# The low part of the next batch's x: subtracted on DVE instead of Pool

**Profile.** How to read it: one execution, slowest core, us unless ns; L and a number is a source line. 1 busy time by engine, 2 the same in 40 slices (tenths; PEclk the granted TensorE clock), 3 DMA queues, 4 the chain that set the end, 5 groups by cost and what they waited for, 6 DMA issues and landing times. The chain is left out here.

```text
span 1970.9 us, 40002 instructions
## 1 busy us (share of the span) xinstructions
PE 1904.9 (97%) x15232; PEld 1632.5 (83%) x15232; DVE 1565.6 (79%) x2149; ACT 1420.3 (72%) x2793; POOL 1215.7 (62%) x850
## 2 busy tenths in 40 slices
PE   6999999999999999999999999999999999999992
PEld 2799999998998899998999999988999999874440
DVE  5777777788877778778877777788888878858788
ACT  5777777777777777778777777777777777653335
POOL 4556555667855555567755656678655555649941
PEclk7899999999999999999999999999999999999996
DMA  6111111111211111013111110122011101236009
GB/s 215 41 51 60 54 40 35 32 64 57 71 51 59 62 41 32 30 59 107 54 62 58 34 30 30 32 85 64 31 31 32 32 32 73 86 120 239 1 39 388
DMA packets 58287, 133.67 MB, mean 68 GB/s; under 512 B 9328, under 2 KB 9328, under 8 KB 57584
## 3 DMA queue, kind: packets, MB, share of 16 engines
q1 hardware_dynamic: 58096, 131.10, 19.4%
HBM read 84.48 MB, written 33.62 MB: 60 GB/s over the span
## 5 line engine op out<-in xcount | busy, mean ns | idle before, releaser
L760 POOL CAST Ph<-P 128x1024 fp32r<-128x1024 f32 x496 | 725.2, 1462 | 625.4 <-ACT P L518 625.4
L610 DVE TENSOR_REDUCE nb<-scw 128x1 f32<-128x512 f32 (+1 forms) x988 | 680.6, 690 | 287.7 <-PE scw L408 283.2
L529 ACT ACTIVATE scw<-scw,nb 128x512 f32<-128x512 f32 (+1 forms) x988 | 655.7, 664 | 315.8 <-DVE nb L610 315.6
L426 PE MATMUL accb<-Ph,xh 64*128 64x512 f32 x2048 | 807.2, 394 | 1.4 <-ACT tb L539 1.3
L426 PE MATMUL acct<-Ph,xh 64*128 64x512 f32 x2048 | 804.7, 393 | 0.0
L426 PE MATMUL accb<-Ph,xl 64*128 64x512 f32 x2048 | 800.5, 391 | 0.0
L426 PE MATMUL acct<-Ph,xl 64*128 64x512 f32 x2048 | 796.3, 389 | 0.0
L620 DVE TENSOR_TENSOR Pl<-P,Ph 128x1024 fp32r<-128x1024 f32 x512 | 664.5, 1298 | 27.3 <-ACT Ph L523 15.9
L426 PE MATMUL acct<-Pl,xh 64*128 64x512 f32 x2048 | 635.7, 390 | 0.0
L426 PE MATMUL accb<-Pl,xh 64*128 64x512 f32 x2048 | 632.2, 388 | 0.0
L518 ACT ACTIVATE P<-ee 128x1024 f32<-128x1024 f32 x512 | 526.1, 1028 | 82.5 <-PE ee L399 67.0
(11 more groups left out here) (172 smaller groups left out, 1389.9 us busy)
## 6 DMA issues: line engine op xcount, KB each, us to landing
wk<-xt SPq DMA_DIRECT2D x32, 512.0 KB, 3.7
xres<-x SPq DMA_DIRECT2D x32, 512.0 KB, 3.8
x<-xres SPq DMA_DIRECT2D x32, 512.0 KB, 2.8
xr<-x SPq DMA_DIRECT2D x24, 512.0 KB, 8.7
out<-xr SPq DMA_DIRECT2D x24, 512.0 KB, 4.6
R<-rd SPq DMA_DIRECT2D x32, 256.0 KB, 3.1
xn<-x SPq DMA_DIRECT2D x16, 512.0 KB, 12.4
T<-xn SPq DMA_DIRECT2D x64, 100.0 KB
```

The costliest lines, as they stand in the source:

```text
L426: return pe.matmul(to[:, :], w[rows, g * GM + k, c * 128:(c + 1) * 128], p[rows, s, k * QC:(k + 1) * QC], start=g == 0 and i == 0, stop=g ...
L529: nc.scalar.activation(to, to, ACT.Exp, bias=nb[:, t % 2, w:w + 1], accum_out=bsum[:, t % 2, w:w + 1]).then_inc(bsum_done, 1)
L610: nc.vector.tensor_reduce(nb[:, t % 2, w:w + 1], of, AX.X, ALU.max, negate=True).then_inc(nmax_done, 1)
L760: nc.gpsimd.tensor_copy(Ph[:, e % RP, :], P[:, e % 2, :]).then_inc(ph_done, 1)
```

**Starting point.**

| | before |
|---|---|
| time of the profiled execution | 1972.71 us |
| its span in the trace | 1970.9 us |
| PE busy | 1904.9 us (97%) |
| DVE busy | 1565.6 us (79%) |
| ACT busy | 1420.3 us (72%) |
| POOL busy | 1215.7 us (62%) |

**Task.**

```python
def _L0_conv_ref(x, w1, b1):
    B, C, H, W = x.shape
    N = H * W
    xf = x.reshape(B, C, N)
    f = jnp.einsum('kc,bcn->bkn', w1, xf) + b1[None, :, None]     # 16 rows
    energy = jnp.einsum('bkn,bkm->bnm', f, f)
    attention = jax.nn.softmax(energy, axis=-1)
    out = jnp.einsum('bcm,bnm->bcn', xf, attention).reshape(B, C, H, W)
    return x + out * 0.1

def _L1_conv_ref(x, weights, gamma, beta):
    a = _binary_act(x)                 # the sign of x
    bw = _binarize_weights(weights)    # alpha * the sign of the weights
    y = conv3x3(a, bw)
    ...                                # batch normalization of y: yhat
    return yhat * gamma[None, :, None, None] + beta[None, :, None, None] + x
```

**Patch.** The function that subtracts is added to DVE, which calls it in the step in which Pool called it, behind the second maximum and the row statistics of that step. Pool's call inside the steps goes; its calls for batch 0 stay, and so the test for batch 0 goes.

```diff
         @block.vector
+            def lower_x(h):
+                m, p = divmod(h, 2)
+                k = h % (2 * XG)
+                tiles = slice(2 * k, 2 * k + 2)
+                dve.wait_ge(xh_done, h + 1)
+                nc.vector.tensor_tensor(xl[:, tiles, :], landed[m % XB][:, 2 * p:2 * p + 2, :],
+                                        xh[:, tiles, :].bitcast(F32), ALU.subtract).then_inc(xl_done, 1)
...
                 if g == 10 and 0 <= t + 1 < NT:
                     row_sum(t + 1)
+                h = split_at(*divmod(n - 1, G))
+                if h is not None:
+                    lower_x(h)
                 if projected(t, g) is not None:
                     split_f(projected(t, g))
...
         @block.gpsimd
             def lower_x(h):
...
-                if m < XG:
-                    pool.wait_ge(xt_in[m % XB], 16 * (m // XB + 1))
-                    nc.gpsimd.tensor_copy(xh[:, tiles, :], landed[m % XB][:, 2 * p:2 * p + 2, :]).then_inc(xh_done, 1)
+                pool.wait_ge(xt_in[m % XB], 16 * (m // XB + 1))
+                nc.gpsimd.tensor_copy(xh[:, tiles, :], landed[m % XB][:, 2 * p:2 * p + 2, :]).then_inc(xh_done, 1)
                 pool.wait_ge(xh_done, h + 1)
...
                 if part in (3, 5):
                     add_x(t - 1, part // 5)
-                h = split_at(*divmod(n - 1, G))
-                if h is not None:
-                    lower_x(h)
```

**Outcome.** New time over old: 0.9951, so close to no change.

The changed kernel takes 1963.62 us, the median of five runs (1963.21 to 1964.55), against 1973.58 us for the kernel before in the runs beside it (1971.92 to 1973.88). The ratio is 0.9951, with an interval of 0.9938 to 0.9964: faster by about 9.7 us (the two medians lie 10.0 apart). Its profiled execution took 1964.32 us, its span is 1962.4 us.

What follows compares the result with a forecast made beforehand. TensorE was taken to bound the kernel around the borders as elsewhere. Half of the 4 to 9 us put on three borders, some 4 us, was to come back: 1972.6 - 4 = 1968.6 us, range 1964.5 to 1973.5.

Steps and rivals of the forecast that it cites:

- TensorE is held up at the borders through DVE and Pool: At the borders, Pool's subtract was said to lengthen a Pl on DVE by 0.91 us where they meet, delaying TensorE's products.
- The cost of the borders: TensorE's loss at the first border, 1.3 us by idle time or 3.1 by records; 4 to 9 us for three.
- half of it would come back: Of the 4 to 9 us that three borders cost, half was expected back, some 4 us.
- The balance for DVE: Per subtract moved to DVE at the borders: 0.61 us added, 0.91 spared on the Pl, so -0.30 us each.
- All of the Pl's excess, 45 us: Pl's mean over the span, 0.09 us above 1.21, times 512; about what 48 meetings of 0.91 (44 us) would make.
- The way to a slower kernel: 0.61 us overfills DVE's 0.58 idle, maxima come late, about 0.1 us in 48 steps: 1977 us; slower by over 0.2%, 0.14.

**Why the time fell, and why by more than forecast.**

The main cause: at the borders Pool and DVE got in each other's way. (A border is the two tiles, 32 steps, in which the next batch's x is split; in each step Pool rounds the exponentials P to Ph, and DVE makes Pl = P - Ph.) Pool's subtract and DVE's Pl subtraction, both reading two SBUF operands, do not run together; whichever starts first holds the other. In the kernel before 33 Pl began while a subtract ran, and each of them ended 1.08 or 1.09 us after the subtract had ended; a Pl alone takes 1.21. With the 48 subtracts on Pool the 32 steps at the first border took 108.77 us; with fills that held Pool longer but read nothing, in their place, 104.08. So it was not Pool's time. With the subtracts on DVE the steps took 105.50, and the three borders together 317.3 us in place of 326.4: 9.1 us, where the two spans lie 8.5 apart, so the gain is made at the borders. There the same subtract takes as little as 0.65 us of the turns, against 1.29 on Pool, and it stands in DVE's own queue, so that it cannot itself meet a Pl.

How the turns cost is to be seen in the timeline of the kernel before, at a crowded place of the first border (start us, duration us, engine, operation, idle before). DVE:

```profile
477.37 1.60 DVE L620 TENSOR_TENSOR Pl<-P,Ph 128x1024 fp32r<-128x1024 f32 x1
...
481.14 2.30 DVE L620 TENSOR_TENSOR Pl<-P,Ph 128x1024 fp32r<-128x1024 f32 x1 [0.46 <-POOL Ph L760]
483.36 1.27 DVE L610 TENSOR_REDUCE nb<-scw 128x1 f32<-128x512 f32 x2
484.56 2.11 DVE L620 TENSOR_TENSOR Pl<-P,Ph 128x1024 fp32r<-128x1024 f32 x1
```

Pool in the same stretch:

```profile
476.59 1.29 POOL L770 TENSOR_TENSOR tb<-tb,tc 128x512 f32<-128x512 f32 x1
477.85 2.27 POOL L753 TENSOR_TENSOR xl<-wk,xh 128x512 fp32r<-128x512 f32 x1
480.06 1.04 POOL L760 CAST Ph<-P 128x1024 fp32r<-128x1024 f32 x1
481.06 1.29 POOL L775 TENSOR_TENSOR xres<-tb,xres 128x512 f32<-128x512 f32 x1
482.30 2.03 POOL L760 CAST Ph<-P 128x1024 fp32r<-128x1024 f32 x1
484.30 1.28 POOL L753 TENSOR_TENSOR xl<-wk,xh 128x512 fp32r<-128x512 f32 x1
```

Each one waits for the other. The subtract begins at 477.85, is held until the Pl ends at 478.97 and so takes 2.27 us. The rounding Ph comes out only at 481.10, and DVE idles for it. Then Pool's next operation holds the Pl (2.30), the Pl holds the next rounding (2.03 in place of 1.04), and the next subtract holds the next Pl (2.11). The next maxima stand behind those Pl: the first of two runs at 483.36, in one record with the second. That is how the turns reach the other engines: the step between the exponentials here takes 4.47 us before and 3.24 after. Three such steps (4.72, 4.47 and 5.13 us before; 3.51, 3.24 and 3.61 with DVE subtracting one column of 256) hold 3.96 of the 4.68 us that the subtract cost at the first border. In the first two Pool has another operation beside the subtract, as in the rows here; with only those operations cut to one column of 512, and every subtract left on Pool, they fell to 3.80 and 3.08 us and the 32 steps to 105.03, although 15 Pl began while a subtract ran, against 11 before. So it is not the single meeting that costs most, but the chain of them. The third, with two subtracts in a row, stayed at 5.15 us; on DVE it takes 4.11.

After the change the same place reads, on DVE:

```profile
474.79 0.92 DVE L628 TENSOR_TENSOR xl<-wk,xh 128x512 fp32r<-128x512 f32 x1
...
476.24 1.72 DVE L620 TENSOR_TENSOR Pl<-P,Ph 128x1024 fp32r<-128x1024 f32 x1
...
479.24 1.96 DVE L620 TENSOR_TENSOR Pl<-P,Ph 128x1024 fp32r<-128x1024 f32 x1
481.12 0.68 DVE L610 TENSOR_REDUCE nb<-scw 128x1 f32<-128x512 f32 x1
481.72 0.92 DVE L628 TENSOR_TENSOR xl<-wk,xh 128x512 fp32r<-128x512 f32 x1
482.56 0.68 DVE L610 TENSOR_REDUCE nb<-scw 128x1 f32<-128x512 f32 x1
483.16 1.21 DVE L620 TENSOR_TENSOR Pl<-P,Ph 128x1024 fp32r<-128x1024 f32 x1
```

And on Pool:

```profile
475.14 1.73 POOL L780 TENSOR_TENSOR tb<-tb,tc 128x512 f32<-128x512 f32 x1
476.82 2.03 POOL L770 CAST Ph<-P 128x1024 fp32r<-128x1024 f32 x1
478.82 1.29 POOL L785 TENSOR_TENSOR xres<-tb,xres 128x512 f32<-128x512 f32 x1
480.87 1.22 POOL L770 CAST Ph<-P 128x1024 fp32r<-128x1024 f32 x1 [0.76 <-ACT P L518]
484.11 1.17 POOL L770 CAST Ph<-P 128x1024 fp32r<-128x1024 f32 x1 [2.02 <-ACT P L518]
```

The second subtract begins while the rounding is still running (until 482.09), so it takes 0.92 us and not 0.65; the Pl behind it is undisturbed at 1.21, and Pool waits for ACT again.

Ahead of that the turns have not gone. The subtract at 474.79 holds Pool's next operation on the outputs (1.73 in place of 1.29), this holds the Pl (1.72), the Pl a rounding (2.03), and Pool's next operation the next Pl (1.96). So the subtract on DVE still reaches the Pl, by way of Pool. Of the 32 Pl at the first border 19 took over 1.3 us before; 9 did after, each of them begun while one of Pool's operations on the outputs ran; with DVE subtracting one column of 256 none did. The step in front of the one that fell from 4.47 to 3.24 us even grew with this, from 3.75 to 4.19: the two go from 8.22 to 7.43 us together.

Point by point:

- That TensorE is held up at the borders through DVE and Pool, by meetings of Pool's subtract and the Pl, was right, and so was the direction. With fills on Pool, which hold no Pl, the kernel took 1962.29 us against 1974.78.
- The cost of the borders was put at 1.3 to 3.1 us each, 4 to 9 in all, from TensorE's idle time and its missing records in 40 us of the first one, and 9 was called all that the change can win. This is the step that failed: the term was mis-sized. A border lasts two tiles, and the longest of its steps lies outside those 40 us. Taken from the tiles' lengths it is 4.6 us over ordinary tiles at the first border (108.77 - 104.21); over what the borders take with DVE subtracting one column of 256, it is 13.3 us at the three together. The 9.7 us won come by themselves to what had been put as the whole cost.
- That half of it would come back was a guess; half of 4 to 9 is 2 to 4.5 us, of which the forecast took 4, near the upper end. Two thirds of the measured cost did: 9.1 us of the 13.3 at the borders.
- The balance for DVE, each subtract costing it 0.61 us and sparing it the 0.91 by which a Pl was longer, came out with the wrong sign. A subtract takes DVE 0.88 us on the mean, since it often waits for the rounding on Pool (30 of the 48 take 0.92), and relieves the Pl of 0.41 (19.7 / 48). All of the Pl's excess, 45 us, had been put down to the subtracts; with DVE subtracting one column of 256 the Pl take 632.9 us in place of 664.5, so 31.6 us was theirs, 0.66 each. DVE became 14.3 us busier and the kernel faster: what counted was when the Pl, the rounding and the maxima came, not DVE's sum.
- The way to a slower kernel, that 0.61 us beside DVE's row statistics would not fit into its idle time and the maxima would come late, did not come about in sum, but the subtract still costs something on DVE: 1.41 us at the first border, against 0.29 for half a subtract on Pool, whose turn is longer (0.74 against 0.65 us). One reason is in the traces, the way through Pool told above. The two steps in which it is seen take 4.20 and 4.19 us, and 3.51 and 3.43 with DVE subtracting one column of 256, which is 1.45 us together, as much as the whole border differs; and with half a subtract on Pool only 3 Pl took over 1.3 us, in place of 9. Maxima that queue behind the subtract on DVE may be another. No run parts the two.

The Trainium skill, in SBUF — State Buffer, section "Who interferes with whom", says that a DVE instruction with two SBUF inputs contends with a GpSimd (Pool) instruction that reads SBUF and not with one that only writes it, and that contention for the ports which the two share is an exclusive lock. The traces agree on both: 2.12 us for a Pl that starts 0.26 us behind a subtract of 1.29, 1.22 us for one that starts beside a fill. The first of these ends at 469.44, 1.09 us behind the end of the subtract: it waited for the whole of it.

What stays open: the turns do not fill the borders to the last. Pool's operations together with DVE's Pl, subtracts and the rounding of the row shifts, overlaps counted once, cover 100.3 of the 108.77 us at the first border before, 90.9 of 105.50 after and 81.8 of 104.21 in the ordinary pair. So it is single crowded steps that cost, and the sum over a border says at most whether there will be such steps.

**What to carry to other kernels.**

Where two engines take turns, a piece of work can be better placed on the one that is through with it sooner and whose own queue keeps it apart from the work it would meet, even if that engine is the busier one: here DVE became 14.3 us busier, and the kernel takes 9.7 us less. It still takes turns with what is left on the other engine, and here a third of the cost stayed. What such a place can win is read from the length of the whole stage against an ordinary one, not from a window inside it. And before a cost is put down to an engine's time, a write-only filler of the same length, as here, tells whether it is the time or the meeting.

**What the runs showed of the hardware that was not expected.**

Pool's rounding, one operand in SBUF, is held by DVE's subtraction just as a subtract is: 1.04 us alone, 2.03 behind a Pl. A small DVE operation can be held as well. In the kernel before, the rounding of the row shifts, 128x4, took 1.30 us beside a subtract:

```profile
463.06 1.29 POOL L753 TENSOR_TENSOR xl<-wk,xh 128x512 fp32r<-128x512 f32 x1
463.07 1.30 DVE L654 CAST sh<-negm 128x4 fp32r<-128x4 f32 x1
```

In the two tiles in front of it, where no subtract runs beside it, it took 0.17 us. The cost of the meetings was far from even: 0.29, 1.30 and 4.68 us at the first border for a half, three quarters and the whole of the same subtract on Pool.
